# Softmax of cross and causal self attention by halves of eight heads, with banks and a buffer of its own for the second unit

## The chip, the cores and the metric

The program runs on all eight NeuronCores of one Trainium2 chip. Each core takes 4 of the 32 sequences (256 tokens of width 256) through the whole decoder; the cores exchange nothing. The time is the device time of the slowest core in microseconds (us).

## The reference

Two decoder layers on x (32 x 64 x 256) and a context (32 x 64 x 64), in float32. What matters here are two sublayers of the first layer:

```
cross:  q = rope(rms(x) * w), k = rope(rms(ctx) * w), v = ctx      16 heads of 16, 4 key heads
        x = layernorm(x + softmax(causal(q k^T / 4)) v @ w_out^T)
self:   q, k, v = (rms(x) * w_ln1) @ Wq^T, Wk^T, Wv^T               16 heads of 16
        x = 2 x + softmax(causal(q k^T / 4)) v @ Wo^T               (then a mixture of 8 experts, 2 per token)
```

Ahead of them stands a linear attention with its norm. Behind them come the experts, a norm, and the second layer: grouped attention (32 heads of 8), latent attention, and a feed-forward net with ternary weights.

## The kernel before

Every engine has an instruction list of its own, and semaphores order them. A core's 256 tokens are two pairs of sequences, each 128 rows. In the attention sublayers a unit is a pair with all its heads (in grouped attention half of them): scores of 128 rows x 1,024 columns, that is 16 heads of 64 keys, in two PSUM banks of 512 columns. Cross and self attention (`kind` "cross" and "self0") have two units each.

`pipelined` walks over time steps; in each one an engine runs the stages of its list whose lag fits, so that the order of `stages` and the lags set the order of the instructions. For one unit the stages around the change are:

- TensorE `scores` (L876) fills the two score banks: banks 0 and 1 for unit 0, 5 and 7 (cross) or 6 and 7 (self) for unit 1.
- DVE `top` (L1230) takes the maximum of every head over all 1,024 columns, `below_top` (L1237) writes the scores less the maximum to the buffer `sd`.
- ACT `exponent` (L1065) takes the exponential of the 1,024 columns in place.
- TensorE `turn` transposes eight 128 x 128 blocks of it (L898), four into bank 2 and four into bank 3.
- ACT `copy_pt` (L1077) copies bank 2 into the first half of the buffer `pT`, DVE `copy_pt` (L1294) bank 3 into the second half. Both units use these banks and this buffer.
- TensorE `values` (L932) makes 32 small products of `pT` and the values, into bank 4 for both units. The last columns hold the row sums.
- DVE `divide_heads` (L1246, L1251) divides by them, TensorE `turn_heads` (L947) turns the result, ACT `copy_av` (L1091) copies it, TensorE `project_out` (L971) multiplies by the output weights, and DVE `add` (L221) begins the norm, which needs POOL for a power (L241, L276).

In both sublayers TensorE's order is: scores 0, scores 1, turn 0, values 0, turn 1, turn_heads 0, values 1, project_out 0, turn_heads 1, project_out 1. ACT's is exponent 0, copy_pt 0, exponent 1, copy_pt 1, copy_av 0, copy_av 1. In self attention ACT's `spread_v` (L1058), which lays out a pair's values, stands ahead of exponent 0 and, for the second pair, ahead of copy_pt 0.

`keep_warm(bank, n)` (L791) issues n products of 128 x 512 in bfloat16 whose results nobody reads. They stand in `turn` (6 and 2 for the units of cross, 2 and 2 of self) and in `values` (4 and 4, 2 and 2), and in other places that the change leaves.

Beside this, ACT splits expert weights into a rounded part (L1668) and sums the absolute ternary weights (`ternary_sum_act`, L2003): one sum in cross attention, the other in self attention after copy_av 0. POOL clears the value buffer (L698) when cross attention is done, and then subtracts the rounded parts of five pieces of expert weights (L1673) before it comes to the powers of self attention. SP's queue loads the next experts' weights once pieces are split. Latent attention (`latent_dve`, `latent_act`) already takes maximum, subtraction and exponential by halves of 512 columns (L1166, L1168, L1128). The buffer `qts` (8 x 256 columns) is used by latent attention alone.

## Time and profile before

| | us |
|---|---|
| median of 3 runs (lowest, highest) | 282.80 (282.39, 282.84) |
| the profiled execution | 282.63 |
| its span on core 0, the slowest | 280.8 |
| TensorE busy in the span | 250.8 (89%) |
| DVE busy | 188.0 (67%) |
| ACT busy | 132.4 (47%) |
| POOL busy | 109.7 (39%) |
| mean granted TensorE clock | 0.99 |

The span goes from the first instruction to the last of one execution; what the profiled execution's own time has beyond it lies around the instructions. Linear attention fills the time to about 33 us, cross attention to about 56, self attention to 77.67, the experts to 155, and the second layer the rest. A granted clock of 1.00 is 2.4 GHz, 0.50 is 1.2 GHz. TensorE's busy share counts the warm-up products.

### The profile page before, as it was taken

The numbers are of one execution on the slowest core, as the hardware profiler recorded it, in microseconds if no ns is written. First come the engines' busy times: TensorE is split into PE (matmuls) and PEld (weight loads), VectorE is DVE, ScalarE is ACT, GpSimd is POOL, SyncE is SP. The second block draws the span as 40 slices with busy tenths as digits, with TensorE's granted clock in tenths as the row PEclk, the third lists the DMA queues.
The fourth block names the chain that finished last, engine by engine and source line by source line (L and its number), as shares of the span: only waits on it lengthen the run. The fifth ranks groups of instructions, "written<-read, shape, count | busy, mean of one in ns | idle before, by whom it ended". The sixth has DMA issues, their size and how long they took to land.

```text
span 280.8 us, 5184 instructions; the slowest of 8 cores (279.1 to 280.8 us)
## 1 busy us (share of the span) xinstructions
PE 250.8 (89%) x2037; PEld 206.8 (74%) x2037; DVE 188.0 (67%) x384; ACT 132.4 (47%) x276; POOL 109.7 (39%) x105
## 2 busy tenths in 40 slices
PE   2899979789799999888989998899999999988792
PEld 2686437567499998788989587658849999867472
DVE  0117775696547988798786376996626889595855
ACT  1022253487567467845742177574614333355250
POOL 2253200189416747347531233002935876020201
PEclk9999999999999999999999999999999999999888
DMA  6999920006600051562990693000000000000001
GB/s 124 276 333 320 322 87 2 0 4 221 224 7 2 0 224 32 196 224 88 292 339 33 195 327 152 4 2 0 2 0 0 2 0 2 4 0 2 1 0 37
DMA packets 5018, 28.66 MB, mean 102 GB/s; under 512 B 1153, under 2 KB 2177, under 8 KB 3202
## 3 DMA queue, kind: packets, MB, share of 16 engines
q1 hardware_dynamic: 4848, 28.33, 31.0%
q8 instruction: 16, 0.26, 0.4%
q14 instruction: 8, 0.07, 0.1%
q10 hardware_dynamic: 146, 0.01, 0.0%
HBM read 28.07 MB, written 0.26 MB: 101 GB/s over the span
## 4 chain that ended last, share of the span: by engine, by line
PE 37%; DVE 23%; issue 6%; ACT 5%; POOL 1%; POOLq 0%; DVEq 0%; ACTq 0%
PE ps L1553 10%; DVE big_r L1630 5%; DVE work L1945 3%; PE ps L1570 3%; PE ps L791 3%; PE ps L1783 3%; PE ps L1789 2%; PE ps L1892 2%; PE ps L971 2%; PE ps L1913 2%; DVE work L1627 2%; PE ps L1795 1%; DVE mid_r L1673 1%; DVE work_r L1933 1%; PE ps L821 1%
## 5 line engine op out<-in xcount | busy, mean ns | idle before, releaser
L1553 PE MATMUL ps<-big_r,mid_r 128*128 128x256 f32 x384 | 48.9, 286 | 4.8 <-DVE mid_r L1673 3.6
L1553 PEld LDWEIGHTS ps<-big_r,mid_r 128*128 128x128 f32 x384 | 46.6, 191 | 7.0 <-DVE mid_r L1673 4.7
L1673 POOL TENSOR_TENSOR mid_r<-big,mid_r 128x1024 fp32r<-128x1024 f32 x17 | 41.2, 2445 | 6.7 <-ACT mid_r L1668 6.7
L1630 DVE TENSOR_TENSOR big_r<-work,big_r 128x256 fp32r<-128x256 f32 x32 | 35.1, 1098 | 0.9 <-ACT big_r L1608 0.6
L241 POOL TENSOR_TENSOR stat<-stat,tables 128x2 f32<-128x2 f32 (+1 forms) x10 | 7.0, 697 | 70.0 <-DVE stat L234 38.5
L791 PE MATMUL ps<-causal,ident_bf 128*128 128x512 bf16 x117 | 29.4, 383 | 0.6 <-DVE X L1656 0.6
L1668 ACT ACTIVATE mid_r<-big 128x1024 fp32r<-128x1024 f32 x24 | 25.0, 1052 | 0.7 <-DMA big<-in_experts 0.7
L1570 PE MATMUL ps<-mid_r,big_r 128*128 128x256 f32 x192 | 24.2, 283 | 0.0
L1570 PEld LDWEIGHTS ps<-mid_r,big_r 128*128 128x128 f32 x192 | 23.6, 192 | 0.0
L1961 POOL TENSOR_TENSOR work<-work 128x512 f32<-128x512 f32 x12 | 19.3, 1606 | 8.0 <-DVE work L1945 7.8
L1627 DVE TENSOR_TENSOR work<-work,ps 128x256 f32<-128x256 f32 x32 | 13.4, 418 | 12.8 <-ACT work L1603 9.2
L1608 ACT ACTIVATE big_r<-work 128x256 fp32r<-128x256 f32 x32 | 13.3, 416 | 17.0 <-DVE work L1627 16.9
L791 PEld LDWEIGHTS ps<-causal,ident_bf 128*128 128x128 bf16 x117 | 11.2, 100 | 10.9 <-DVE X L1656 0.8
L1945 DVE TENSOR_TENSOR work<-ps,tables 128x512 f32<-128x512 f32 x24 | 15.5, 686 | 5.4 <-PE ps L1892 4.4
L1603 ACT ACTIVATE work<-ps 128x256 f32<-128x256 f32 x32 | 12.2, 380 | 10.4 <-PE ps L1553 10.0
L1892 PE MATMUL ps<-x_high,mid_r 128*128 128x256 f32 x96 | 15.8, 282 | 0.2 <-DVE XT_r L326 0.2
L898 PEld LDWEIGHTS ps<-tables,work 128*128 128x128 f32 x80 | 8.9, 141 | 7.1 <-issue 3.1
L898 PE MATMUL ps<-tables,work 128*128 128x128 f32 x80 | 11.2, 278 | 3.1 <-ACT work L1065 1.5
L1892 PEld LDWEIGHTS ps<-x_high,mid_r 128*128 128x128 f32 x96 | 13.3, 189 | 0.7 <-issue 0.7
L1833 DVE TENSOR_TENSOR mid_r<-ps,mid_r 128x384 fp32r<-128x384 f32 x16 | 8.6, 555 | 7.2 <-ACT mid_r L1819 6.4
L1230 DVE TENSOR_REDUCE scores_max<-ps 128x16 f32<-128x1024 f32 x8 | 9.8, 1222 | 2.4 <-PE ps L876 2.0
L1783 PE MATMUL ps<-big 128*128 128x192 f32 x64 | 11.0, 328 | 0.0
(248 smaller groups left out, 493.7 us busy)
## 6 DMA issues: line engine op xcount, KB each, us to landing
big<-in_experts SPq DMA_DIRECT2D x8, 1536.0 KB, 7.6
big<-in_latent SPq DMA_DIRECT2D x2, 2048.0 KB, 16.4
big<-in_latent SPq DMA_DIRECT2D x1, 2560.0 KB, 12.6
big<-in_ffn SPq DMA_DIRECT2D x1, 2048.0 KB, 26.0
big<-in_latent SPq DMA_DIRECT2D x1, 1536.0 KB, 11.3
big<-in_early SPq DMA_DIRECT2D x1, 1288.0 KB, 10.8
big<-in_early SPq DMA_DIRECT2D x1, 512.0 KB, 6.6
big<-in_early SPq DMA_DIRECT2D x2, 256.0 KB, 8.3
```

The costliest lines, as they stand in the source:

```text
L791: nc.tensor.matmul(ps[:, bank, :], ident_bf[:, :], causal[:, :], start=True, stop=True)
L898: mm = pe.transpose(ps[:, 2 + half, n * P:(n + 1) * P], sd[:, us, (4 * half + n) * P:(4 * half + n + 1) * P], T.ident)
L1553: mm = pe.matmul(ps[:, 2 * n + m % 2, 0:GT], w[:, kc * I + m * P:kc * I + (m + 1) * P], x_parts[:, b, kc, c * GT:(c + 1) * GT], start=y + ...
L1570: mm = pe.matmul(ps[:, 4 + t, 0:D], hidden[:, us, a, m, t * P:(t + 1) * P], expert[slot][b].down[:, m * D:(m + 1) * D], start=m + y == 0, ...
L1627: dve.tensor_tensor(h_full[:, m % 2], silu[:, m % 2], ps[:, 2 + m % 2, 0:GT], ALU.mult).then_inc(moe.h.sem, 1)
L1630: dve.tensor_tensor(hidden[:, us, 1, m - 1], h_full[:, (m - 1) % 2], hidden[:, us, 0, m - 1].bitcast(F32), ALU.subtract).then_inc(moe.h_lo ...
L1668: nc.scalar.activation(piece_of(w_parts[e % 2][:, 0], n), piece_of(raw[e % 2], n), ACT.Copy).then_inc(moe.w_high.sem, 1)
L1673: eng.tensor_tensor(piece_of(w_parts[e % 2][:, 1], n), piece_of(raw[e % 2], n), piece_of(w_parts[e % 2][:, 0], n).bitcast(F32), ALU.subtra ...
L1783: mm = pe.matmul(bank[:, kc * QC:(kc + 1) * QC], lw.wq[:, at0 * D + kc * P:at0 * D + (kc + 1) * P], lw.wkcq[:, at0 * QC:(at0 + 1) * QC], s ...
L1892: mm = pe.matmul(ps[:, 2 * t + x, 0:GT], fold_q[:, a, kc, at0:at0 + P], (x_high, XT_r)[b][:, kc, bass.ds(i * GT, GT)], start=y + kc == 0, ...
L1945: ins = dve.tensor_tensor(turned[:, t, 2 * n:2 * n + 2].rearrange("p x (b s) -> p x b s", s=S), halves_in, table, ALU.mult)
L1961: pool.tensor_tensor(turned[:, b, 0::2], turned[:, b, 0::2], turned[:, b, 1::2], ALU.add).then_inc(qry.add.sem, 1)
```

## The change

Cross and self attention take maximum, subtraction and exponential in two halves of 512 columns (eight heads), each half with its own semaphore count; TensorE transposes a half when its exponential is done. ACT copies both turned halves, and DVE's copy is gone. Unit 1 gets its turned exponentials in banks 0 and 1 (after unit 0's scores are read), its copies in the second buffer `pT_second` (the first half of `qts`), and its value products in bank 5. So `turn` and `values` of unit 1 no longer wait for unit 0's copies and divisions. The warm-up products in `turn` become 2 and 0 in both sublayers, and those in `values` go. The second ternary sum moves to the first step of self attention, ahead of ACT's first copy. Latent attention has only its counts written anew; grouped attention keeps whole units.

```diff
+        def head_bank(L, u):
+            return 6 if L.kind == "self1" else 4 + u
...
+        pT_second = qts[:, 0:4, :].rearrange("p a (b t) -> p (a b) t", b=2)
+        def turned_exp(L, u):
+            return pT_second if u and L.kind in ("cross", "self0") else pT
+        def turn_bank(L, u, half):
+            return half if u and L.kind in ("cross", "self0") else 2 + half
...
             def turn(i, k):
-                if not L.kind == "self1":
+                if L.kind == "latent":
                     wait_freed(pe, s.ptc0, u, 1)
-                    keep_warm(2, {"cross": (6, 2), "self0": (2, 2), "latent": (8, 0)}[L.kind][u])
+                    keep_warm(2, (8, 0)[u])
+                elif L.kind != "self1":
+                    if u:
+                        wait_done(pe, s.subbed, 0, 2)
+                    keep_warm(turn_bank(L, u, 0), 2 - 2 * u)
...
                 for half, copied, full in ((0, s.ptc0, s.pt0), (1, s.ptc1, s.pt1)):
                     if L.kind == "latent":
                         pe.wait_ge(s.normed.sem, s.normed.base + 2 * u + half + 1)
-                    wait_freed(pe, copied, u, 1)
+                    elif L.kind != "self1":
+                        pe.wait_ge(s.exped.sem, s.exped.base + 2 * u + half + 1)
+                    if L.kind in ("self1", "latent"):
+                        wait_freed(pe, copied, u, 1)
...
             def values(i, k):
-                wait_freed(pe, s.normed, u, 1)
-                if L.kind != "self1":
-                    keep_warm(HEAD_BANK[L.kind], 4 if L.kind == "cross" else 2)
+                if L.kind == "self1":
+                    wait_freed(pe, s.normed, u, 1)
+                wait_done(pe, s.vbd, p)
                 wait_done(pe, s.ptc0, u)
-                wait_done(pe, s.vbd, p)
...
             def exponent(i, k):
+                for c in range(2):
+                    act.wait_ge(s.subbed.sem, s.subbed.base + 2 * u + c + 1)
+                    own = sd[:, us, c * 512:(c + 1) * 512]
+                    act.activation(own, own, ACT.Exp, scale=L.scale).then_inc(s.exped.sem, 1)
...
             def copy_pt(i, k):                                      (ACT)
-                wait_freed(act, s.av, u, 1, 2 if L.kind == "latent" else 1)
...
+                to = turned_exp(L, u)
+                act.activation(to[:, 0:4], ps[:, turn_bank(L, u, 0), :]..., ACT.Copy).then_inc(s.ptc0.sem, 1)
+                wait_done(act, s.pt1, u)
+                act.activation(to[:, 4:8], ps[:, turn_bank(L, u, 1), :]..., ACT.Copy).then_inc(s.ptc1.sem, 1)
...
-            if L.kind == "self0":
-                stages += [(lambda i, k: k or ternary_sum_act(1), g.out)]
...
             stages += [(exponent, g.scores)]
+            if L.kind == "self0":
+                stages += [(lambda i, k: k or ternary_sum_act(1), g.project)]
...
             def below_top(i, k):                                    (DVE)
+                if L.kind != "self1":
+                    for c in range(2):
+                        scored, high = bank(u)[:, c], scores_max[:, us, 8 * c:8 * c + 8]
+                        dve.tensor_reduce(high, scored, AX.X, ALU.max).then_inc(s.maxed.sem, 1)
+                        dve.wait_ge(s.maxed.sem, s.maxed.base + 2 * u + c + 1)
+                        dve.tensor_tensor(sd[:, us, c * 512:(c + 1) * 512]..., scored, high..., ALU.subtract).then_inc(s.subbed.sem, 1)
+                    return
...
-            stages += ([(copy_pt, g.turn)] if L.kind in ("cross", "self0") else [])      (DVE)
```

## Rows read from the trace of the kernel before

**Rows 1.** Chain that ended last: start us, us, engine and line

```profile
77.67 1.69 PE ps L1553 x12
```

**Rows 2.** Timeline of core 7: start, us, engine, line, operation, tiles, shapes

```profile
76.08 1.70 PE L1553 MATMUL ps<-big_r,mid_r 128*128 128x256 f32 x12
```

**Rows 3.** The cores' spans and mean granted clocks

```profile
core 0: 280.8 us, clock 0.990
...
core 7: 279.1 us, clock 0.989
```

**Rows 4.** Timeline of core 0, cross attention, unit 0

```profile
38.23 1.23 DVE L1230 TENSOR_REDUCE scores_max<-ps 128x16 f32<-128x1024 f32 x1 [1.75 <-PE ps L876]
...
39.48 1.22 DVE L1237 TENSOR_TENSOR work<-ps,scores_max 128x1024 f32<-128x1024 f32 x1
...
40.63 1.21 DVE L1230 TENSOR_REDUCE scores_max<-ps 128x16 f32<-128x1024 f32 x1
40.74 1.06 ACT L1065 ACTIVATE work<-work 128x1024 f32<-128x1024 f32 x1 [1.64 <-DVE work L1237]
...
41.85 1.10 PE L898 MATMUL ps<-tables,work 128*128 128x128 f32 x8 [0.74 <-ACT work L1065]
...
42.55 0.60 ACT L1077 ACTIVATE work<-ps 128x512 f32<-128x512 f32 x1 [0.76 <-PE ps L898]
...
43.02 0.68 DVE L1294 COPY work<-ps 128x512 f32<-128x512 f32 x1
...
43.75 1.13 PE L932 MATMUL ps<-work 128*64 128x34 f32 x32
```

**Rows 5.** Timeline of core 0, cross attention, unit 1

```profile
46.35 1.03 PE L791 MATMUL ps<-causal,ident_bf 128*128 128x512 bf16 x4
...
47.31 1.13 PE L932 MATMUL ps<-work 128*64 128x34 f32 x32
```

**Rows 6.** Timeline of core 0, latent attention, whose halves have 512 columns

```profile
243.79 0.69 DVE L1166 TENSOR_REDUCE scores_max<-ps 128x8 f32<-128x512 f32 x1 [3.17 <-PE ps L1869]
244.51 0.69 DVE L1168 TENSOR_TENSOR work<-ps,scores_max 128x512 f32<-128x512 f32 x1
245.12 0.68 DVE L1166 TENSOR_REDUCE scores_max<-ps 128x8 f32<-128x512 f32 x1
245.24 0.63 ACT L1128 ACTIVATE work<-work 128x512 f32<-128x512 f32 x1 [1.92 <-DVE work L1168]
```

**Rows 7.** Timeline of core 0, causal self attention

```profile
64.13 1.35 ACT L1058 ACTIVATE work<-ps 64x64 f32<-64x64 f32 x8
...
66.16 1.13 PE L932 MATMUL ps<-work 128*64 128x34 f32 x32 [0.32 <-ACT work L1077]
...
67.67 1.04 PE L898 MATMUL ps<-tables,work 128*128 128x128 f32 x8
...
69.29 1.13 PE L932 MATMUL ps<-work 128*64 128x34 f32 x32
```

**Rows 8.** Timeline of core 0, ACT between the two sublayers

```profile
50.07 1.90 ACT L2003 ACTIVATE up_q<-big 128x2048 bf16<-128x2048 f32 x1
...
55.54 0.38 ACT L1033 ACTIVATE work<-ps 128x256 f32<-128x256 f32 x1 [2.14 <-PE ps L821]
```

**Rows 9.** Timeline of core 0, POOL in self attention

```profile
58.94 11.66 POOL L1673 TENSOR_TENSOR mid_r<-big,mid_r 128x1024 fp32r<-128x1024 f32 x5
...
72.82 0.55 POOL L276 TENSOR_TENSOR stat<-stat,tables 128x1 f32<-128x1 f32 x1 [2.21 <-DVE stat L270]
```

**Rows 10.** Timeline of core 0, eight transposes at the lower clock

```profile
265.98 1.97 PE L2182 MATMUL ps<-tables,work 128*128 128x128 f32 x8
```

**Rows 11.** Windows of core 0: length, busy us by engine, granted clock, DMA share, GB/s

```profile
252.00:254.00 2.00, 0.73 (x6) 0.50 (x6) 1.93 (x5) 1.20 (x2) 0.00 (x0) 1.00 0.00 0
...
262.00:264.00 2.00, 0.49 (x4) 0.20 (x2) 1.86 (x9) 0.00 (x0) 0.00 (x0) 1.00 0.00 0
...
264.00:270.00 6.00, 5.19 (x21) 2.83 (x21) 4.22 (x16) 2.96 (x5) 0.87 (x1) 0.72 0.00 0
```

More of the change, by code:

```diff
@@ L608, in decoder @@
         counted = {n: 0 for n in (SOFT + " " + POST).split()}
+        HALVED = ("cross", "self0", "latent")
         def soft(kind, drop, **k):
@@ L617, in soft @@
                 times = k.get("upp", 1) if n in UNIT_STEPS else 1
-                if kind == "latent" and n in ("maxed", "subbed", "exped", "summed", "inv", "normed"):
+                if kind == "latent" and n in ("summed", "inv", "normed") or kind in HALVED and n in ("maxed", "subbed", "exped"):
                     times *= 2
@@ L680, in k_bank @@
             return (6, 7)[p] if L.kind == "self0" else 6
-        HEAD_BANK = {"cross": 4, "self0": 4, "self1": 6}
+        def head_bank(L, u):
+            return 6 if L.kind == "self1" else 4 + u
         TURNED = {"cross": (6, D), "self0": (6, D), "self1": (2, P)}
@@ L890, in turn @@
                         pe.wait_ge(fold.dve.sem, FOLD_WIDE)
-                if L.kind != "latent":
+                if L.kind == "self1":
                     wait_done(pe, s.exped, u)
@@ L918, in values @@
                 u, us, p, slot, a_unit = at(L, i, k)
-                wait_freed(pe, s.normed, u, 1)
-                if L.kind != "self1":
-                    keep_warm(HEAD_BANK[L.kind], 4 if L.kind == "cross" else 2)
+                if L.kind == "self1":
+                    wait_freed(pe, s.normed, u, 1)
+                wait_done(pe, s.vbd, p)
                 wait_done(pe, s.ptc0, u)
-                wait_done(pe, s.vbd, p)
-                heads, (out_heads, width) = head_values(L, slot), head_sums(L)
+                heads, (out_heads, width), turned_p = head_values(L, slot), head_sums(L, u), turned_exp(L, u)
                 for n in range(8):
@@ L931, in values @@
                         rb = slice(64 * b, 64 * b + 64)
-                        mm = pe.matmul(out_heads[rb, m, :], pT[:, n, rb], heads[:, b, {"cross": g, "self0": n, "self1": n % 4}[L.kind], :],
+                        mm = pe.matmul(out_heads[rb, m, :], turned_p[:, n, rb], heads[:, b, {"cross": g, "self0": n, "self1": n % 4}[L.kind], :],
                                        start=True, stop=True)
@@ L939, in turn_heads @@
                 if L.kind != "self1":
-                    wait_done(pe, s.subbed, PAIRS - 1)
+                    wait_done(pe, s.subbed, PAIRS - 1, 2)
                 elif u + 1 < 2 * PAIRS:
@@ L963, in project_out @@
                 if L.kind != "self1":
-                    wait_done(pe, s.subbed, PAIRS - 1, 2 if L.kind == "latent" else 1)
+                    wait_done(pe, s.subbed, PAIRS - 1, 2)
                 pairs = {"cross": [(avT[:, us, a], early.x_o, a) for a in range(2)],
@@ L1063, in exponent @@
                 u, us, p, slot, a = at(L, i, k)
-                wait_done(act, s.subbed, u)
-                act.activation(sd[:, us], sd[:, us], ACT.Exp, scale=L.scale).then_inc(s.exped.sem, 1)
+                if L.kind == "self1":
+                    wait_done(act, s.subbed, u)
+                    act.activation(sd[:, us], sd[:, us], ACT.Exp, scale=L.scale).then_inc(s.exped.sem, 1)
+                    return
[3 more added lines that the diff above has]
+                    act.activation(own, own, ACT.Exp, scale=L.scale).then_inc(s.exped.sem, 1)
             def square(i, k):
@@ L1075, in copy_pt @@
                 wait_done(act, s.pt0, u)
-                wait_freed(act, s.av, u, 1, 2 if L.kind == "latent" else 1)
-                act.activation(pT[:, 0:4], ps[:, 2, :].rearrange("p (n t) -> p n t", n=4), ACT.Copy).then_inc(s.ptc0.sem, 1)
                 if L.kind == "self1":
-                    wait_done(act, s.pt1, u)
-                    act.activation(pT[:, 4:8], ps[:, 3, :].rearrange("p (n t) -> p n t", n=4), ACT.Copy).then_inc(s.ptc1.sem, 1)
+                    wait_freed(act, s.av, u, 1)
+                to = turned_exp(L, u)
+                act.activation(to[:, 0:4], ps[:, turn_bank(L, u, 0), :].rearrange("p (n t) -> p n t", n=4), ACT.Copy).then_inc(s.ptc0.sem, 1)
+                wait_done(act, s.pt1, u)
+                act.activation(to[:, 4:8], ps[:, turn_bank(L, u, 1), :].rearrange("p (n t) -> p n t", n=4), ACT.Copy).then_inc(s.ptc1.sem, 1)
             def copy_av(i, k):
@@ L1243, in divide_heads @@
                 wait_done(dve, s.av, u)
-                out_heads, width = head_sums(L)
+                out_heads, width = head_sums(L, u)
                 inv = scores_inv[:, us].rearrange("p (m x) -> p m x", x=2)
@@ L1287, in spread_k @@
                     split_low(dve, moe.w_low, 0, 0)
-            def copy_pt(i, k):
-                u, us, p, slot, a = at(L, i, k)
-                wait_done(dve, s.pt1, u)
-                wait_freed(dve, s.av, u, 1, 2 if L.kind == "latent" else 1)
-                dve.tensor_copy(pT[:, 4:8], ps[:, 3, :].rearrange("p (n t) -> p n t", n=4)).then_inc(s.ptc1.sem, 1)
             def spread_v(i, k):
@@ L1335, in soft_dve @@
                            (post(lambda p, slot: dve_mean_square(L, p, slot)), g.out + 1)]
-            stages += [(top, g.scores), (below_top, g.scores)]
-            stages += ([(copy_pt, g.turn)] if L.kind in ("cross", "self0") else []) + (fold_stage(fold_dve, 0) if L.kind == "self1" else [])
+            stages += [(below_top, g.scores)]
+            stages += (fold_stage(fold_dve, 0) if L.kind == "self1" else [])
             stages += [(divide_heads, g.turn), (post(add), g.out)]
```

13 lines of the change are left out of this document (7 added, 6 removed).

## The prediction

> **What bounds the kernel now.** I read the chain of waits first. It reaches the start of the expert stage at 77.67 us, where TensorE begins its product stream [rows 1], and the timeline shows one thread leading up to it: both softmax sublayers run with little beside them that is not waited for. The second thing to read is whether time won before that point survives to the end. The eight cores are an experiment of their own here. They reach the softmax stages at different times: core 7 starts its experts at 76.08 us, core 0 at 77.67, 1.59 us apart [rows 1, 2], and their spans are 279.1 and 280.8 us, 1.7 apart [rows 3]. What is early at the start of the experts is early at the end, one for one.
>
> The timeline of cross attention then shows a relay. DVE waits for the scores of unit 0, takes the maximum of all 1,024 columns (38.23, 1.23 us; it is free for the next at 40.63), subtracts (39.48, 1.22); only then can ACT take the exponential (40.74, 1.06), only then TensorE turn it (41.85, 1.10 for eight transposes), and two engines copy the turned halves out (ACT 0.60, DVE 0.68 from 43.02) before the value products start at 43.75 [rows 4]. Unit 1 waits behind it: its transposes write the same two banks and its copies the same buffer, so they come after unit 0's values, and four warm-up products stand ahead of its own value products, 46.35 to 47.38; those start at 47.31 and end at 48.44 [rows 5]. The output projection and the norms follow from there.
>
> **The change, part by part.**
> *Halves, unit 0 of cross.* Latent attention already works in halves, so their price is in the trace: a 512-column maximum starts at 243.79, its subtraction 0.72 us later, the next maximum 0.61 after that, and the 512-column exponential starts 0.04 after a subtraction ends and lasts 0.63 [rows 6]. One half thus takes 1.33 us of DVE, both 2.66, against 2.40 now (38.23 to the 40.63 at which DVE is free again, 1.25 + 1.15). From the same 38.23: subtractions end at 39.64 and 40.97, exponentials at 40.31 and 41.64. The second exponential ends only 0.16 before the 41.80 of today (40.74 + 1.06), but the first four transposes are then already done (half of 1.10), so four are left: 41.68 to 42.3. ACT copies the first half 41.55 to 42.15, under these transposes, and the second 42.33 to 42.93. Values of the first half run 42.3 to 42.87, of the second 42.98 to 43.55, where they end today at 44.88 (43.75 + 1.13). That is 1.33 earlier.
>
> *Halves, unit 1 of cross.* DVE starts it at 40.88 and finishes subtracting at 42.29 and 43.62. ACT has the copies of unit 0 until 42.93, then the exponentials: 42.85 to 43.48, 43.66 to 44.29. TensorE turns from 43.6 to 44.2 and 44.34 to 44.95. It needs nothing of unit 0 but that the score banks are read (the new wait on the subtractions, long past), and the copies (44.3 to 44.9 and 44.98 to 45.58) go to a buffer of their own. Behind the transposes stands the turning of unit 0's heads: in self attention today 0.58 lie between transposes and values (68.71 to 69.29), warm-up products included [rows 7]; I take 0.4. So values of unit 1 start at 45.35 and end at 46.5, where today they end at 48.44. DVE divides unit 0's heads from 43.64, in the place of the copy that it lost. Gain of cross: 1.9 us. The warm-up products (16 in these places before, two after) are inside this sum: the four of 46.35 alone reach past the copy that the values wait for. Bounds: 1.2 if unit 1 wins nothing beyond unit 0's 1.33 and ACT starts its halves with gaps; 2.3 if each half's handover is as tight as latent's exponential (0.04) and the turning of the heads hides.
>
> *Causal self attention.* Here ACT has other work. It spreads the second pair's values from 64.13 to 65.48, after the projection that TensorE makes for it, and that stands ahead of the copy of unit 0 [rows 7]. However early the exponential of unit 0 is in halves, its copy starts at 65.5 as before, and value products at 66.16. With both copies on ACT the second one ends at 66.6, in time for the second half of the products; they end at 67.29 (66.16 + 1.13), no change. The two exponentials of unit 1 then end at 67.1 and 67.65, later than one of 1.06 would. But TensorE turns unit 1 today only at 67.67, behind two warm-up products [rows 7]; now it starts at 67.3, the second four at 67.85, ending near 68.4 instead of 68.71. Copies end at 68.5 and 69.05. Values of unit 1 start at 68.75 instead of 69.29. Gain: 0.5. Bounds: 0.3 lost if ACT's copies come a full 0.6 apart plus a wait each, up to 0.9 won.
>
> *ACT's order.* The sum over the down weights (1.90 us and a readout of some 0.1) [rows 8] moves from the middle of self attention to ahead of its first copy. There ACT sits idle for 2.14 us until the projection [rows 8], so it is hidden with about 0.15 to spare; without that cover it would cost its 2.0. From where it left, nothing is won: TensorE's head turn was later than its end.
>
> *Pool.* It splits expert weights in five pieces from 58.94 to 70.60, and then must take the power for the norm at 72.82 [rows 9]. Its start follows cross attention, so it moves up 1.9; the power would be wanted 2.4 earlier, at 70.4, Pool is free at 68.7. The cover holds. Expert loads on SP's queue follow these splits and are wanted much later. Latent and grouped attention get new counts and the same work: zero.
>
> *Small pieces against fixed costs.* The rows price the halving: 2 x 0.63 = 1.26 for an exponential that takes 1.06 whole, 2.66 against 2.40 on DVE [rows 4, 6]. The Trainium skill speaks against the change here ("VectorE: DVE Perf Modes", section "The TRN2 errata"): a fixed cost is paid by each instruction and "a single large tile pays it once". The trace agrees, with 0.20 us on ACT and 0.26 on DVE per unit. Taken alone that makes self attention lose, which is the first rival.
>
> **Sum.** 1.9 + 0.5 = 2.4 us. The profiled execution took 282.63 us with a span of 280.8, 1.83 outside it, which the change does not touch: 280.2. It stands 0.17 below the median of 282.80, so the median comes to 280.4.
>
> **The rivals.**
> *ACT becomes the bound.* In the 4 us from 64.13 it gets 0.6 of copy and 0.2 of splitting more per unit. For it: it is already the engine that sets 65.48. Against: unit 1's transposes have 0.6 us of slack from the warm-up products that go. Then self attention loses 0.3, cross wins 1.6: 281.5.
> *The gain of cross is taken back before the experts*, by the moved weight sum outgrowing its gap by more than its 0.15 or by Pool. Against: the covers above. For a whole loss both would have to be off by 2 us: 282.7, no change.
> *TensorE's clock falls (slower).* 20 of the 24 warm-up products in these places go. The trace shows one fall: after 2 us in which TensorE was busy for 0.49 at 262 to 264, the granted clock is 0.72 on average over 264 to 270, that is 1.2 GHz for 3.4 of 6 us, and eight transposes take 1.97 instead of 1.10 [rows 4, 10, 11]. Such a stretch costs at most half its length, 1.7 us, if all of it is on the path. One leaves 0.7 of the gain (282.1), and from the second on the kernel is slower: 280.4 + 3.4 = 283.8. It decides from 2.4 us lost. Against: at 252 to 254 TensorE was busy for 0.73 of 2 us and the clock stayed at 1.00 [rows 11]; after the change the leanest stretch of cross, 40.3 to 43.55, still holds three fours of transposes or values at some 0.57 and one more, 2.2 of 3.3 us. The Trainium skill ("TensorE: Matmul & The Clock Gate", "HAM oscillation") warns that pauses between bursts make the engine start each burst at the low clock. By that rule both sublayers would hold such stretches, the same 283.8; the trace has shown it only for a pause twice as empty.
>
> **How the numbers follow.** Forecast 0.71 (own range 279.8 to 281.0); ACT the bound 0.12; one low stretch 0.05; taken back 0.05; two or more low stretches 0.07. The likeliest is 280.4. For 8 in 10 I take 279.6 to 282.1: below it lies an overlap better than latent's, above it the last two cases. About 0.2% (0.6 us) is what a measurement here tells from no change: faster 0.87, same 0.06, slower 0.07.
>
> **What would show it.** Right: value products of unit 1 in cross end 8.3 us after the first maximum starts (today 10.2), in self attention 0.5 nearer to the first maximum; the experts start 2.4 earlier, near 75.3 on core 0; ACT's weight sum ends before the projection; the clock stays at 1.00 until the experts. Wrong: ACT named as what the turned values of self attention wait for, a clock under 1.00 between 38 and 80 us, idle time of the norms before Pool, or an expert stage longer than before.

## The result and the profile after

The median after is 279.69 us (4 runs, 278.65 to 280.07), the one before, run beside it, 282.82 (282.39 to 282.97). The ratio is 0.9886, interval 0.9857 to 0.9915: 1.1% faster, 3.1 us. The forecast of 280.4 had the sign, but 2.4 us of gain where 3.1 came; the 282.8 that it started from, times the ratio, is 279.57, just under the lower end of its range (279.6). The profiled execution took 278.65 us with a span of 276.8. Some executions fall into a slower state, in which the cores show a lower clock; ratios and counts of cores below leave them out, the medians do not.

The cores of the changed kernel (span, mean granted TensorE clock):

```profile
core 0: 276.8 us, clock 0.989
core 1: 275.4 us, clock 0.995
core 2: 276.1 us, clock 0.996
core 3: 276.2 us, clock 0.989
core 4: 276.6 us, clock 0.990
core 5: 276.4 us, clock 0.996
core 6: 276.5 us, clock 0.990
core 7: 276.1 us, clock 0.996
```

What the reader is to see here is the clock. Before, core 0 and core 7 stood at 0.990 and 0.989 [rows 3]; now four of the eight cores (1, 2, 5, 7) stand at 0.995 or 0.996. The prediction had nothing about that.

The changed kernel's timeline of core 0, cross attention (start, us, engine, line, operation; in brackets the idle time before and what ended it):

```profile
36.89 0.69 DVE L1261 TENSOR_REDUCE scores_max<-ps 128x8 f32<-128x512 f32 x1 [1.74 <-PE ps L891]
37.61 0.69 DVE L1263 TENSOR_TENSOR work<-ps,scores_max 128x512 f32<-128x512 f32 x1
...
38.34 0.63 ACT L1092 ACTIVATE work<-work 128x512 f32<-128x512 f32 x1 [0.58 <-DVE work L1263]
...
39.66 0.63 ACT L1092 ACTIVATE work<-work 128x512 f32<-128x512 f32 x1 [0.69 <-DVE work L1263]
40.20 0.58 ACT L1106 ACTIVATE work<-ps 128x512 f32<-128x512 f32 x1
...
40.34 0.66 PE L920 MATMUL ps<-tables,work 128*128 128x128 f32 x4 [0.66 <-ACT work L1092]
...
40.93 1.42 PE L953 MATMUL ps<-work 128*64 128x34 f32 x32
41.04 0.60 ACT L1108 ACTIVATE work<-ps 128x512 f32<-128x512 f32 x1 [0.26 <-PE ps L920]
...
42.30 1.35 PE L920 MATMUL ps<-tables,work 128*128 128x128 f32 x8
...
43.49 0.38 PE L968 MATMUL ps<-tables,head_out 128*128 128x128 f32 x2
...
43.80 1.20 PE L953 MATMUL ps<-work,qts 128*64 128x34 f32 x32
```

From the start of the first maximum, unit 0's values start after 4.04 us (40.93 - 36.89; before 43.75 - 38.23 = 5.52 [rows 4]) and unit 1's after 6.91 (before 47.31 - 38.23 = 9.08 [rows 5]). The halves keep the price that latent attention's rows gave them (0.72 us from a maximum to its subtraction [rows 6], here 37.61 - 36.89 = 0.72). Unit 1's eight transposes start at 42.30, right behind unit 0's values, and nothing stands between the turned heads at 43.49 and unit 1's values at 43.80.

Self attention, ScalarE's sum ahead of it, Pool, and the experts on the same core:

```profile
49.85 1.91 ACT L2028 ACTIVATE down_q<-big 128x2048 fp32r<-128x2048 f32 x1
...
57.06 0.69 DVE L1261 TENSOR_REDUCE scores_max<-ps 128x8 f32<-128x512 f32 x1 [0.25 <-PE ps L891]
...
60.70 1.35 ACT L1079 ACTIVATE work<-ps 64x64 f32<-64x64 f32 x8
...
62.08 0.60 ACT L1106 ACTIVATE work<-ps 128x512 f32<-128x512 f32 x1
...
62.82 1.13 PE L953 MATMUL ps<-work 128*64 128x34 f32 x32 [0.85 <-ACT work L1106]
...
63.88 1.10 PE L920 MATMUL ps<-tables,work 128*128 128x128 f32 x8
...
65.31 1.13 PE L953 MATMUL ps<-work,qts 128*64 128x34 f32 x32
...
68.84 0.55 POOL L276 TENSOR_TENSOR stat<-stat,tables 128x1 f32<-128x1 f32 x1 [1.72 <-DVE stat L270]
...
73.69 1.69 PE L1578 MATMUL ps<-big_r,mid_r 128*128 128x256 f32 x12
```

The first copy still waits behind the spread values (L1079, 60.70 to 62.05), and the values follow it. Unit 1's values start 65.31 - 57.06 = 8.25 us after self's first maximum, just where the prediction's steps put them. The power on Pool is idle for 1.72 us before it, and what ends that is DVE, so Pool's cover held. The experts start at 73.69 instead of 77.67 [rows 1]. Not all of that is the change: the core reached its first maximum at 36.89 instead of 38.23 [rows 4], 1.34 us earlier, before any changed instruction. The other 2.64 us are the change's.

That split gives a measure that the whole time, whose cores start some tenths to 3 us apart, can't give. From here on **cross** is the time from the first maximum of cross attention to the first of self attention, **self** the time from there to the experts' first product, **rest** from there to the end of the span. On core 0 before, the first maximum of self attention is this row of its timeline:

```profile
60.50 1.23 DVE L1230 TENSOR_REDUCE scores_max<-ps 128x16 f32<-128x1024 f32 x1 [0.25 <-PE ps L876]
```

So cross was 60.50 - 38.23 = 22.27 and self 77.67 - 60.50 = 17.17; after, 57.06 - 36.89 = 20.17 and 16.63. Both repeat to 0.03 us over all eight cores and from one execution to the next while the clock holds.

The rest is 203.0 to 203.5 us on the cores of before. After, it is 203.1 to 203.4 on cores 0, 3, 4 and 6, but 202.1 to 202.3 on the four with the higher clock. Windows of the feed-forward stage, changed kernel, core 0 and then core 1 (length, busy us of PE, PEld, DVE, ACT and POOL, granted clock, DMA share, GB/s):

```profile
258.00:260.00 2.00, 0.38 (x4) 0.20 (x2) 1.86 (x9) 0.00 (x0) 0.00 (x0) 1.00 0.00 0
260.00:262.00 2.00, 1.12 (x5) 0.43 (x4) 1.79 (x7) 0.59 (x2) 0.65 (x1) 0.61 0.03 8
262.00:264.00 2.00, 2.00 (x10) 1.39 (x9) 1.69 (x8) 1.48 (x3) 0.22 (x1) 0.54 0.00 0
...
258.00:260.00 2.00, 0.41 (x2) 0.20 (x2) 1.86 (x7) 0.24 (x1) 0.00 (x0) 1.00 0.00 0
260.00:262.00 2.00, 1.39 (x7) 0.67 (x8) 1.62 (x7) 1.24 (x3) 0.87 (x1) 1.00 0.03 8
262.00:264.00 2.00, 1.96 (x13) 1.02 (x11) 1.68 (x8) 1.34 (x3) 0.00 (x0) 1.00 0.00 0
```

Both cores pass the same pause of TensorE ahead of the first feed-forward product (0.38 and 0.41 us busy in two). On core 0 the granted clock then averages 0.61 and 0.54 over the next two windows, that is 1.2 GHz for most of 4 us; on core 1 it stays at 1.00. This is the fall that rows 10 and 11 showed of before. It costs 1.0 us of the rest. Counted over all executions in this study, a core whose mean clock is under 0.993 being one with the fall, it came on 512 of 536 cores before the change (96%) and on 45 of 80 after it (56%).

How much of that reaches the time is another question, because the time is that of the slowest core. In all 67 executions of the kernel before and in all 10 of the changed one, the core with the longest span is one with the fall. So the 1.0 us is inside both times, and a rarer fall shortens the time only by leaving fewer cores that can be the last. An estimate: take the core spans of the two kernels with the pause filled (`after_ffn_warm` and `before_ffn_warm` below, where no core falls), add 1.0 us to 96% or to 56% of the cores at random, and the longest span differs by about 0.2 us.

### The profile page after: what moved, and what is told of

Read it like the earlier page. It is cut to its first block, busy times and chain, and to the rows that moved or that the text cites. A ratio compares the mean times of both kernels' runs of the same rounds, so it can differ in the third digit from the quotient of the medians.

```text
span 276.8 us, 5143 instructions; the slowest of 8 cores (275.4 to 276.8 us)
## 1 busy us (share of the span) xinstructions
PE 246.2 (89%) x2008; PEld 204.9 (74%) x2017; DVE 186.2 (67%) x388; ACT 134.7 (49%) x284; POOL 109.7 (40%) x105
## 4 chain that ended last, share of the span: by engine, by line
PE 37%; DVE 23%; issue 7%; ACT 5%; POOL 1%; POOLq 0%; DVEq 0%; ACTq 0%
PE ps L1578 10%; DVE big_r L1655 5%; DVE work L1970 3%; PE ps L1595 3%; PE ps L806 3%; PE ps L1808 3%; PE ps L1814 2%; PE ps L1917 2%; PE ps L992 2%; PE ps L1938 2%; DVE work L1652 2%; PE ps L1820 1%; DVE mid_r L1698 1%; DVE work_r L1958 1%; PE ps L836 1%
## 5 line engine op out<-in xcount | busy, mean ns | idle before, releaser
L806 PE MATMUL ps<-causal,ident_bf 128*128 128x512 bf16 x90 | 22.2, 379 | 1.3 <-DVE X L1681 0.8
L806 PEld LDWEIGHTS ps<-causal,ident_bf 128*128 128x128 bf16 x97 | 9.3, 99 | 9.6 <-DVE X L1681 0.8
L1865 POOL TENSOR_TENSOR big_r<-big,big_r 128x512 fp32r<-128x512 f32 x8 | 9.9, 1264 | 2.2 <-ACT big_r L1840 2.2
```

Of the source, the lines that this page charges most:

```text
L806: nc.tensor.matmul(ps[:, bank, :], ident_bf[:, :], causal[:, :], start=True, stop=True)
```

## The experiments

Theory A, as held after the result: of the 3.1 us, 2.64 are the two stages, and the rest comes mostly from the rarer fall. Within the stages the open question is which part of the change pays: the halves, the own banks and buffer, ScalarE's copies, or the warm-up products that went. All kernels differ from before or after by what their diff shows. A fall in the last column is any that brings a core's mean clock under 0.993, wherever it comes. The measures are from the profiled executions; cross and self are of the cores whose clock held there.

| kernel | median, us | ratio to before (interval) | cross | self | cores with a fall |
|---|---|---|---|---|---|
| before | 282.6 to 282.8 | | 22.27 | 17.17 | 512 of 536 |
| after, again | 279.72 | 0.9893 (0.9871, 0.9914) | 20.17 | 16.63 | 45 of 80 (with the first) |
| `after_ffn_warm` | 278.53 | 0.9858 (0.9836, 0.9880) | 20.17 | 16.63 | 0 of 40 |
| `before_ffn_warm` | 281.32 | 0.9956 (0.9942, 0.9969) | 22.27 | 17.28 | 0 of 88 |
| `after_cold` | 283.17 | 0.9994 (0.9963, 1.0026) | 19.79 | 16.63 | 72 of 72 |
| `halves_only` | 282.50 | 0.9997 (0.9983, 1.0010) | 22.32 | 17.28 | 62 of 72 |
| `own_only` | 282.40 | 0.9997 (0.9984, 1.0010) | 22.27 | 17.28 | 70 of 80 |
| `nowarm_only` | 281.86 | 0.9976 (0.9961, 0.9992) | 20.75 | 16.63 | 41 of 72 |
| `after_warm` | 282.17 | 0.9984 (0.9971, 0.9998) | 21.65 | 17.27 | 77 of 80 |
| `after_pad` | 282.41 | 0.9991 (0.9981, 1.0001) | 20.17 | 19.05 | 80 of 80 |
| `after_dve_self` | 279.94 | 0.9900 (0.9885, 0.9915) | 20.17 | 16.63 | 26 of 32 |
| `after_sum_back` | 279.46 | 0.9875 (0.9860, 0.9890) | 20.17 | 16.63 | 14 of 32 |
| `best2` | 278.53 | 0.9851 (0.9836, 0.9866) | 19.79 | 16.53 | 0 of 32 |

**The changed kernel again, unedited.**

> The changed kernel once more. Theory A: the change wins 2.64 us inside the two sublayers on every core (cross 22.27 to 20.17 us from its first maximum to that of self attention, self 17.17 to 16.63 from there to the experts), and what the first median had beyond it (3.13 less 2.64, 0.5 us) came from when the loads let the cores start and from the clock fall near 260 us, which cost about 1.0 us on the cores that had it (203.1 to 203.5 us behind the start of the experts against 202.1 to 202.3). Then the windows 22.27 to 20.17 and 17.17 to 16.63 repeat to 0.02 us, and the median is 279.6 to 280.3. Theory B: the change itself makes the start or the last stage shorter; then the gain is 3.1 to 3.3 again, and the first maximum comes earlier than before's on every core.

Cross and self came back to 0.02 us. Its rest is 203.05 to 203.3 on five cores and 202.2 on three, so the split by the fall is no accident of one execution.

**The fall taken away, from both kernels.** Nine more warm-up products stand ahead of the first feed-forward pair:

```diff
-                if p:
-                    keep_warm(5, 3)
+                keep_warm(5, 3 if p else 6)
...
-                if p:
-                    keep_warm(0, 1)
+                keep_warm(0, 1 if p else 3)
```

> The changed kernel with warm-up products in the gap ahead of the first feed-forward pair: six ahead of its transposes, three ahead of its up products. Theory A: the granted clock stays at 1.00 there on all cores, the time behind the start of the experts is 202.1 to 202.4 us everywhere, and the median falls by 0.6 to 1.0 us to about 279.0, with less scatter. Theory B (the fall costs nothing on the slowest core, as DVE's chain is longer): median unchanged, 279.7.

> The kernel before with the same nine warm-up products ahead of the first feed-forward pair, nothing of the change. Theory A: the fall of all eight cores goes, 282.8 becomes 281.7 to 282.0, and the distance to the changed kernel with the same products is 2.64 us within 0.3: the change without the clock's part. Theory B: the distance stays at 3.1 or more.

With the pause filled no core falls, in 40 and 88 cores, and the rest is 202.0 to 202.3 everywhere. The changed kernel gains another 1.2 us in the median (279.72 to 278.53), the kernel before 1.3 (282.63 to 281.32); both are more than expected (0.6 to 1.0, and 0.8 to 1.1). The longest core span, which has the fall in both kernels, is shorter by 1.0 and 1.2 us on average. Windows of core 0 of `after_ffn_warm`, same columns:

```profile
258.00:260.00 2.00, 2.00 (x13) 1.10 (x11) 1.64 (x8) 0.00 (x0) 0.47 (x1) 1.00 0.06 12
260.00:262.00 2.00, 1.78 (x10) 0.77 (x9) 1.83 (x8) 0.43 (x2) 0.00 (x0) 1.00 0.00 0
262.00:264.00 2.00, 1.59 (x12) 1.03 (x11) 1.69 (x7) 1.83 (x4) 0.87 (x1) 1.00 0.00 0
```

TensorE's two near-empty microseconds are gone and the clock stays at 1.00. The mean core spans of the two kernels are 275.78 and 278.42, 2.64 apart. That is the change without the fall; their stages are 2.75 apart (2.10 and 0.65, as `before_ffn_warm` has the two waits ahead of the values in the changed kernel's order and a self of 17.28), so the spans follow them to 0.1. Without the added products the mean core spans are 279.46 and 276.32, 3.14 apart: 2.64, and 96% less 56% of 1.0 us, 0.4; the last 0.1 is within the scatter of the cores' starts. So for the mean of the cores Theory A stands. For the time it says too much: the longest spans average 276.80 and 279.58 without the fall, 2.78 apart, and 277.79 and 280.80 with it, 3.01 apart. The rarer fall is thus worth some 0.2 us of the time, and the scatter of the executions leaves that uncertain by as much.

**Each part alone, on the kernel before.** `halves_only` takes maxima, subtractions and exponentials in halves, with the old banks, buffer, copies and warm-up products. `own_only` gives unit 1 its banks and buffer. `nowarm_only` only takes out the 20 products:

```diff
-                    keep_warm(2, {"cross": (6, 2), "self0": (2, 2), "latent": (8, 0)}[L.kind][u])
+                    keep_warm(turn_bank(L, u, 0), 2 - 2 * u)      (banks 2 and 3 for both units here)
...
-                if L.kind != "self1":
-                    keep_warm(HEAD_BANK[L.kind], 4 if L.kind == "cross" else 2)
```

> The kernel before with one part of the change: maximum, subtraction, exponential and transposes by halves; shared banks and buffer, all 24 warm-up products, DVE's copy and the place of the weight sum as before. Theory A (the parts need each other): DVE now copies the second half of unit 0 only behind unit 1's four pieces, 5.3 us after the first maximum, and the six warm-up products hold the first transposes back to 2.9 us; gain 0.2 to 0.3 us in cross and 0.2 in self, 0.4 in all. Theory B (the halves are the gain, as the prediction's working for unit 0 would have it): cross wins 1.3 and more.

> The kernel before with another part alone: banks 0 and 1, the second buffer and bank 5 for unit 1; whole units, all warm-up products, DVE's copy. Theory A: unit 1's transposes stand in TensorE's order behind unit 0's value products and its warm-up products anyway, so the freed waits win 0.0 to 0.1 us. Theory B (unit 1 was held by unit 0's banks and buffer): 0.5 us and more.

> The kernel before without the 20 warm-up products that the change takes out, nothing else. Theory A: the two ahead of unit 1's transposes and those ahead of its value products stood in the way: 0.6 us won in cross, 0.5 in self, 1.1 in all, with the granted clock at 1.00 in both sublayers. Theory B (they were hidden): within 0.2 us of before. The clock's rival: windows under 1.00 between 38 and 78 us, and a gain turned into a loss.

Neither the halves nor the banks alone give anything (0.4 us was expected of the halves). Taking out the warm-up products alone gives 1.52 of cross's 2.10, where 0.6 was expected, and all of self's: 16.63, as in the changed kernel (the three kernels share a swapped pair of waits that costs self 0.11, see below). Where cross's 1.52 comes from is seen on core 0 of `nowarm_only`:

```profile
36.03 1.23 DVE L1248 TENSOR_REDUCE scores_max<-ps 128x16 f32<-128x1024 f32 x1 [1.74 <-PE ps L891]
...
39.66 1.10 PE L916 MATMUL ps<-tables,work 128*128 128x128 f32 x8 [1.60 <-ACT work L1081]
...
41.10 1.13 PE L948 MATMUL ps<-work 128*64 128x34 f32 x32 [0.34 <-ACT work L1094]
```

The transposes start 3.63 us after the first maximum, as before (41.85 - 38.23 = 3.62 [rows 4]), but the values after 5.07 instead of 5.52.

What blocks the halves is seen on core 0 of `halves_only`:

```profile
40.78 1.03 PE L806 MATMUL ps<-causal,ident_bf 128*128 128x512 bf16 x4
...
41.73 0.66 PE L952 MATMUL ps<-work 128*64 128x34 f32 x16
42.13 0.68 DVE L1326 COPY work<-ps 128x512 f32<-128x512 f32 x1
...
42.86 0.66 PE L952 MATMUL ps<-work 128*64 128x34 f32 x16 [0.47 <-DVE work L1326]
...
45.00 1.03 PE L806 MATMUL ps<-causal,ident_bf 128*128 128x512 bf16 x4
...
45.95 1.13 PE L952 MATMUL ps<-work 128*64 128x34 f32 x32
```

Unit 0's values begin 0.6 earlier than before (41.73 is 4.91 after that core's first maximum at 36.82), but their second half waits for DVE's copy, which comes behind DVE's halves of unit 1; and four warm-up products stand ahead of the values of each unit. The copy's move to ScalarE would take this wait away; no run moves that copy alone, or leaves only it out, so its share in cross is argued from these rows and not shown.

The price of fewer warm-up products is in `nowarm_only` too. Windows of its core 1 and then its core 0, the first of each laid over the same part of the stage:

```profile
39.60:41.60 2.00, 0.40 (x4) 0.34 (x4) 1.97 (x3) 1.06 (x1) 0.00 (x0) 1.00 0.00 0
...
42.00:44.00 2.00, 1.67 (x30) 1.46 (x29) 1.11 (x2) 1.61 (x2) 0.00 (x0) 0.69 0.00 0
44.00:46.00 2.00, 2.00 (x19) 1.93 (x17) 0.68 (x2) 0.30 (x1) 0.00 (x0) 0.50 0.00 0
...
38.00:40.00 2.00, 0.40 (x4) 0.34 (x4) 1.97 (x3) 1.06 (x1) 0.00 (x0) 1.00 0.03 10
40.00:42.00 2.00, 1.67 (x39) 1.45 (x37) 1.50 (x2) 1.64 (x2) 0.00 (x0) 1.00 0.00 0
```

```profile
41.27 1.10 PE L916 MATMUL ps<-tables,work 128*128 128x128 f32 x8 [1.60 <-ACT work L1081]
42.70 1.92 PE L948 MATMUL ps<-work 128*64 128x34 f32 x32 [0.33 <-ACT work L1094]
44.55 1.86 PE L916 MATMUL ps<-tables,work 128*128 128x128 f32 x8
```

Both cores run the same instructions with the same idle 1.60 us ahead of unit 0's transposes, busy for 0.40 of two us. On cores 1 and 6 the clock then falls to 1.2 GHz, on core 1 32 values take 1.92 us instead of 1.13, and cross takes 22.27 and 22.19 instead of 20.75. On the other six it holds. Cores 1 and 6, whose mean clocks are 0.985 and 0.984, have the fall in the feed-forward stage too; over all executions 26 of 72 cores show such a mean clock (0.984 to 0.986). This is the prediction's slower rival, at 1.5 us a stretch (it had at most 1.7). It takes much of the gain back: only 0.75 us of the median (282.61 to 281.86) is left of the 2.06 that the stages lost where it held. In the changed kernel TensorE has no such pause. Between its first maximum and unit 1's values the leanest two us of core 0 are these, and in the whole of both sublayers it is busy for 1.00 of two us at the least:

```profile
38.40:40.40 2.00, 1.09 (x6) 0.49 (x7) 1.93 (x4) 1.31 (x3) 0.00 (x0) 1.00 0.02 7
```

The clock held there on the 16 cores that were profiled, and `after_ffn_warm`, with the same two sublayers, has no fall anywhere on 40 cores.

**The warm-up products back in the changed kernel.** `after_warm` has the 20 again, 6 and 2, 2 and 2 in `turn`, 4 and 4, 2 and 2 in `values`.

> The changed kernel with the 20 warm-up products put back. Theory A: they are nowhere hidden any more. Cross, 20.17 us from its first maximum to that of self attention, becomes 21.9 to 22.2, self 16.63 becomes 17.1 to 17.5: 2.0 to 2.6 of the 2.64 us are gone and the median is within 0.8 us of before's. Theory B (halves and own banks carry the gain by themselves): at most 0.8 us of it goes.

Cross is 21.65 and self 17.27. So of the expected loss of 2.0 to 2.6 us 2.1 came, a little less in cross and all of it in self. Halves, own banks and ScalarE's copies together give 0.62 with the warm-up products and 0.58 without (20.75 to 20.17), only in cross; the products give 1.5 either way. In self attention the three give nothing either way.

**Still fewer warm-up products.** `after_cold` drops the remaining ones of both sublayers, all but the 18 that open cross attention:

```diff
-                    keep_warm(5, 2 if p else 18)
+                    keep_warm(5, 0 if p else 18)
...
-                        keep_warm(2, 2)
                         pe_transpose_x(cross, p, slot)
...
-                    keep_warm(turn_bank(L, u, 0), 2 - 2 * u)
+                    pass
...
-                    keep_warm(3, 3)
-                if L.kind == "self0":
-                    keep_warm(2, 3)
```

> The changed kernel without the other warm-up products of the two sublayers (two in each first turn, two and three ahead of the transposes of x and of the second projection; the 18 ahead of cross attention stay). Rival of the prediction, the clock: if these few products are what holds the clock, it falls between 37 and 75 us, eight transposes take 1.97 instead of 1.04 there, and the time rises by 1 to 3 us. Theory A: TensorE is busy enough without them at most places; the clock holds or falls once, and the time is within 0.3 us of the changed kernel, or a little shorter where a product stood in the way.

Where the clock held, cross fell to 19.79. But it fell in one place or another: on core 2 the projections of self attention ran at half speed. Two windows of that core, and its 16 products, which take 2.05 us at full clock:

```profile
48.00:50.00 2.00, 0.73 (x4) 0.49 (x5) 1.74 (x6) 1.30 (x5) 0.05 (x1) 1.00 0.00 0
50.00:54.00 4.00, 3.28 (x20) 2.88 (x20) 2.42 (x8) 3.04 (x6) 1.05 (x2) 0.61 0.00 0
```

```profile
53.57 3.78 PE L835 MATMUL ps<-XT,big 128*128 128x128 f32 x16 [0.72 <-ACT XT L308]
```

Cross took 22.60 there; on cores 0, 4 and 5 self took 16.80 to 17.05 instead of 16.63. Over its executions the mean clocks of cores go down to 0.967, where the changed kernel's lowest is 0.989. The kernel as a whole is no faster than before the change. The rival was real; the change stops short of it.

**Is the fall's place a matter of time?** `after_pad` gives the gain back as work that computes nothing, ahead of the experts:

```diff
             wait_done(pe, causal_self.s.xt_stored, PAIRS - 1)
+            keep_warm(1, 12)
             moe_pe()
```

> The changed kernel with twelve more warm-up products (128x128 by 512 columns, 0.213 us each at full clock) on TensorE between its wait for the last output of self attention and the experts: the stages ahead of it stay 2.64 us shorter than before, and 2.56 us of work that computes nothing follow, so the experts start where they started before. Theory of two terms (2.64 us of shorter stages, and about 0.5 us because the clock falls on fewer cores in the feed-forward part when everything after the experts comes earlier): self's stage 16.63 + 2.56 = 19.19 us from its first maximum to the experts, the fall back on nearly every core (over 85% of them below a mean clock of 0.993), and the median of a run back at 282.5 us. Rival, that the rarer fall belongs to the changed instructions and not to the time at which the stage comes: still about half of the cores with the fall, and 282.1 us. Rival, that part of the 2.64 us is hidden behind the first expert weights or the like: less than 2.56 us is lost, under 281.8 us.

Self grew by 2.42, the fall is back on every core, and the time is back at that of before. Two things follow. Time won ahead of the experts does reach the end one for one, as the prediction read from the two cores. And the changed instructions don't protect the feed-forward stage: all of them are in `after_pad`, which only comes later, and 80 of 80 cores fall. The start relative to the core's own first instruction doesn't decide alone, though. In the profiled executions of this study, cores whose experts started at 73.06 and 73.20 had the fall, and ones at 74.08 and 74.13 had not. `after_dve_self` and `after_sum_back`, which have the same stage times, show it on 26 and 14 of 32 cores, and `own_only` and `halves_only`, whose experts start about as late as before, on 70 of 80 and 62 of 72, less than the kernel before. What else it depends on stays open.

**ScalarE's load in self attention.** `after_dve_self` returns the second copy of self attention to DVE:

```diff
             def copy_pt(i, k):                                      (ACT)
...
+                if L.kind in ('self0',):
+                    return
                 wait_done(act, s.pt1, u)
...
+            stages += ([(copy_pt, g.turn)] if L.kind in ('self0',) else [])   (DVE)
```

> The changed kernel, but in self attention VectorE copies the second half of the turned exponentials, as before the change; cross attention and all else as changed. Theory that ScalarE has become the bound of self attention (it is busy without a gap from 60.70 to 64.20 us in the changed profile): self's stage goes from 16.63 to 16.2 to 16.4 us, the unit 1 values begin earlier than 8.25 us after the first maximum, and a run takes 279.3 to 279.5 us. Rival, that self's last wait is another (VectorE's own chain, whose work the copy lengthens): self stays at 16.6 to 16.9 us and a run at 279.7 to 280.0 us.

The theory that ScalarE had become the bound of self falls: 16.63, with unit 1's values at 8.25, to 0.02 us the same. ScalarE is busy without a gap there, and still only its first copy is waited for. Unit 1's transposes wait for TensorE itself, which on core 0 of the changed kernel is in unit 0's values until 63.88. The median is 279.94 with the fall on 26 of 32 cores, within the scatter of the changed kernel's (278.65 to 280.18).

**The ternary sum's place.** `after_sum_back` puts it back behind the copy of unit 0's turned heads:

```diff
+            if L.kind == "self0":
+                stages += [(lambda i, k: k or ternary_sum_act(1), g.out)]
...
-            if L.kind == "self0":
-                stages += [(lambda i, k: k or ternary_sum_act(1), g.project)]
```

> The changed kernel, but with ScalarE's half of the ternary weights' sum (1.9 us) back in the stage of self attention in which it stood before the change; all else as changed. Theory of the prediction (the sum is hidden in either place while it lies in a gap of ScalarE): in the old place it falls between the copies of the turned exponentials, which the changed kernel now has ScalarE do for both halves, so one of them is late by up to 1.9 us less what is slack: self's stage 16.8 to 17.6 us, a run 279.9 to 280.7 us. Rival, that the old place is as free as the new: self's stage within 0.05 us of 16.63, a run 279.7 us.

The rival was right: self 16.63 on all cores, no cost. The sum is hidden in either place; moving it was worth nothing either way. (The theory had it between the turned copies; it comes behind them.) The 279.46 against 279.72 is within the scatter.

**What the runs point to, together.** `best2` has the nine products ahead of the feed-forward stage, DVE's second copy in self attention, the waits of before in `values`, and two fewer products on the way into self attention. Beside the edits shown above it has these two:

```diff
-                        keep_warm(2, 2)
                         pe_transpose_x(cross, p, slot)
...
-                wait_done(pe, s.vbd, p)
                 wait_done(pe, s.ptc0, u)
+                wait_done(pe, s.vbd, p)
```

> The changed kernel with what the runs so far point to: nine warm-up products ahead of the first feed-forward pair, VectorE again copying the second half in self attention, the two waits ahead of the value products in the order that they had before the change, and two of the warm-up products between cross attention's last scores and self attention taken out. By the terms: cross 20.17 us (19.8 if those two products are on the path, as they were where the clock held without them), self 16.5 us by the wait order alone and 16.1 to 16.3 if ScalarE's copy bounds it, 202.2 us from the experts to the end on every core: a run 277.7 to 278.3 us against 278.5 for the changed kernel with the nine products alone. Rival, that the clock falls in cross attention again once two products are gone: single cores 2 us longer and a run over 280 us.

Cross 19.79 and self 16.53 on all eight cores, as the terms said, no fall on 32 cores, and unit 0's values in self start at 5.66 instead of 5.76, as before the change. The clock held in cross. The median of 278.53 misses the expected 277.7 to 278.3. The mean core span, 275.50, is 0.28 below that of `after_ffn_warm`, and the stages are 0.48 shorter; the other 0.2 is of the size by which the cores' starts scatter between executions. By the runs' medians the two can't be told apart; both are about 1.4 to 1.5% faster than before the change.

## Why the prediction was right or wrong

- **What is early at the experts is early at the end: right.** With the fall out of both kernels, 2.75 us of stages appear as 2.64 us of mean core span, 0.1 being the scatter of the starts, and `after_pad` gives them back.
- **Self attention, 0.5: right, 0.54.** Its steps named what pays: the two warm-up products ahead of unit 1's transposes go, ScalarE's spread values hold the first copy in place. `nowarm_only` confirms it: those products are all of the gain. One small loss was not seen: the pair of waits ahead of the values changed places, so that unit 0's values start 0.10 later. It did not show in the forecast's sum, because unit 1's transposes start 6.82 us after the first maximum (63.88 - 57.06), where the prediction had 6.8.
- **Cross attention, 1.9: mis-sized, 2.10.** The term at fault is the 0.4 us between unit 1's transposes and its values, taken from self attention [rows 7], where warm-up products stood in it. Here the transposes end at 43.65 and the values start at 43.80, 0.15: the turned heads fit in with them. The steps ahead of it came within 0.15. This is 0.2 us of the miss, and it is shown.
- **Whom cross's gain belongs to: wrong.** The step "that is 1.33 earlier" of unit 0 was put down to halves, and the warm-up products were named only for unit 1. In `nowarm_only` unit 0's values start 5.07 us after the first maximum instead of 5.52: the four products ahead of unit 0's values held them up as well. The rest of the change then brings them from 5.07 to 4.04, but only 0.65 of that 1.03 reaches unit 1's values (43.59 - 36.03 = 7.56 in `nowarm_only`, 6.91 here). Halves, banks and copies bring 0.6 of 2.1, the products 1.5. The size of the gain is no luck, as the steps were timed as if the products were gone; it was only credited to the wrong part.
- **The rest unchanged: wrong.** The sum took everything behind the experts as it stood, with the one low stretch that the trace showed [rows 11]. That stretch was read as a property of the kernel, present on every core. It is one that some cores have and others not, on 96% of them before and on 56% after, and `after_pad` brings it back by 2.4 us of delay alone. It is worth 0.4 us in the mean of the cores, but only about 0.2 in the time, as the slowest core had it in every execution.
- **What of the 0.7 us is explained.** The two stages gave 0.24 more than forecast and the rarer fall some 0.2. The last 0.2 to 0.3 has no cause that a run shows; it is well inside the measured ratio's interval, which spans 0.8 us to either side. The 0.03 by which 279.57 lies under the range means nothing by itself.
- **The clock rival: right to be there, and rightly held unlikely.** The prediction held that 0.73 us busy in 2 had left the clock at 1.00 [rows 11], that only a pause twice as empty had not, and that the changed kernel has no such pause. The runs bear this out: the falls in the feed-forward stage and in `nowarm_only` stand behind pauses busy for 0.38 to 0.41 of two us, and the changed kernel's relay is busy for 1.09. What it missed is that such a pause brings the fall on some cores and not on others. The Trainium skill ("TensorE: Matmul & The Clock Gate", section "HAM oscillation — how this bites in real kernels") describes a kernel in which a pause between bursts makes every next burst start at the low clock. The traces agree in part: on core 2 of `after_cold` cross took 22.60 us instead of 19.79 with such a fall, but in `nowarm_only` six of eight cores kept the clock behind the same pause.
- **Covers of the ternary sum and of Pool: right.** The sum runs 49.85 to 51.76 and its readout ends by 51.85, the copy it could hold up starts at 52.10 when TensorE is done; and that it had no price elsewhere `after_sum_back` shows. Pool still waits 1.72 for DVE.
- **The other rivals.** ScalarE as the bound: no, by `after_dve_self`. The gain taken back: no.

## What to carry to other kernels

Products issued only to keep the clock up are work on TensorE's queue: put them where the engine waits anyway (nine such products ahead of the feed-forward stage won 1.2 us, twenty in the relay cost 2.1), and ask of each group, with its start and end in the timeline, whether the next real product was already ready. The split into halves paid only together with banks, a buffer and copies that kept the relay free: halves and banks each brought nothing alone, and all of it together 0.6 us. When two windows of a trace are compared, lay them over the same instructions: cut at even microseconds, the same pause of `nowarm_only` reads 0.40 of two us on core 0 and 0.73 on core 1. And before a time is carried over unchanged past a stage, look at whether the clock's falls there are on all cores alike, and whether the slowest core has one.

## What the runs showed of the hardware

- **One pause, two outcomes.** With the same instructions and the same idle 1.60 us, the clock fell on cores 1 and 6 of `nowarm_only` and held on six. In the feed-forward stage, behind the same pause, it fell on 56% of the cores after the change and on 96% before, and on all 80 with 2.4 us put back. The Trainium skill ("TensorE: Matmul & The Clock Gate", section "What's actually happening") says that the monitor behind the clock runs freely and doesn't restart with a kernel. The split between cores would fit that, but no run here shows the monitor itself.
- **The price of one fall** was 1.0 us in the feed-forward stage (rest 203.0 to 203.5 against 202.0 to 202.3) and 1.5 in cross attention (22.27 and 22.19 against 20.75).
- **The order of two waits.** With the wait that ends last (the copy) issued second instead of first, unit 0's values in self attention start 5.76 us after the first maximum instead of 5.66, within 0.02 in every kernel with that order, with the warm-up products and without, and self is 0.10 longer.
